# One added 32-row gather on GpSimd, and one wait taken from a VectorE cast, in a DLRM tower on one core

## The chip, the cores and the metric

The kernel runs on one core of one Trainium2 chip. A time is the device time of one execution in microseconds (us). The kernel before took 154.57 us in the median of three runs (154.05, 154.57 and 155.55).

The engines are named as in the profile: PE is TensorE (matrix multiplication, PEld its weight loads), DVE is VectorE, ACT is ScalarE, POOL is GpSimd, SP is SyncE. SPq and ACTq are instructions of SP and ACT that issue a DMA.

## The reference

For each of 512 samples, 32 embedding rows of 256 numbers are looked up, one in each of 32 tables (1000, 1250 or 12500 rows). All pairs of the 32 rows are multiplied, and three dense layers follow:

```python
e = jnp.stack([tbl_0[ids[:, 0]], tbl_1[ids[:, 1]], ..., tbl_31[ids[:, 31]]], axis=1)
dots = jnp.einsum('bnd,bmd->bnm', e, e)          # then only the pairs i < j
h = jnp.concatenate([z, dense_ctx], axis=1)      # 496 products and 16 dense values
h = jnp.maximum(h @ W_top1 + b_top1, 0.0)        # 512 x 512
h = jnp.maximum(h @ W_top2 + b_top2, 0.0)        # 512 x 256
y = h @ W_top3                                   # 256 x 1
```

## The kernel before, in words

The program is written engine by engine, with every wait given by hand as a semaphore and a value; each engine runs its own list in order.

**Two ways of looking up.** Six of the 32 tables are loaded whole into the tile `front` (1000 rows of each, as 125 partitions by 8 pieces) and looked up by matrix products. For that, `spread_ids` (L408) multiplies the ids of four small tables (`ids_few_r`, 4 x 512) by a spreading matrix (`spread_r`), so that each id stands on 125 partitions in a PSUM bank. Then, for each of 6 tables and each of 8 pieces, so 48 times: ACT rounds the piece to `small_hi` (L595, called from L681 and L682), DVE compares the spread ids with the piece's row numbers to make `one_hot` (L739) and forms the remainder `small_lo` (L748), and PE multiplies `one_hot` by both parts (L418). DVE does its list strictly in order: `one_hot`, then `small_lo`, which waits for ACT's `small_hi` of that piece; between them, in the first two pieces, it makes the remaining gather indices (L742, L728, L730).

The remaining rows come by gathers: POOL makes 103 of them (L396), one after the other, each of 128 rows of 1 KB into the tile `rows`, by indices `idx` and `idx_shared` that DVE adds up from `ids_sb` and `base_sb`. The first gather waits for the first sum, L801. One more group of 128 rows is read by SP, row by row, into `sp_rows` (L372).

**After the lookups** PE turns the gathered rows (L443, `turned`), ACT and DVE copy them into place, PE multiplies each sample's 32 rows with each other (L472 and L478, `gram`), and for each of 4 chunks of 128 samples the products are flipped (DVE L776, L781), packed (PE L489) and sent through the three layers (L498, L507, L514). The last chunk has lines of its own (L570, L576, L583, L589). Matmuls on a tile of zeros (L520, L530, `warm`) fill some of PE's waits.

**The start.** After a barrier, SP issues the loads of `ids_sb`, `ids_few` and `small_rows_sb`, then those of `front`: for the first table one DMA for its last partitions (L344) and four for two pieces each (L347). ACT issues the loads of `base_sb` and `spread_sb` and some others, and casts `spread_sb` to `spread_r`. DVE clears `warm`, sets `ones`, makes the first indices (L801) and casts `ids_few` to `ids_few_r` (L804). Before the cast stands the wait for `spread_ready`, the semaphore of ACT's cast; PE, ahead of L408, waits for both casts by itself.

Of the kernel before, what the change touches and what calls it, by code (L numbers as in the profile page):

```python
# [7 lines left out]
I32 = mybir.dt.int32  # L8
# [3 lines left out]
P = 128  # L12
QUAD = 32
# [7 lines left out]
def table_bases(rows):  # L21

    bases, at = [], 0
    for r in rows:
        bases.append(at)
        at += r
    return bases


def dlrm_tower(nc, ids, row_base, tables, ids_small, small_tables, small_rows, spread, dense_t, identity,  # L30
# [4 lines left out]
    D = tables.shape[1]  # L35
# [49 lines left out]
    with ExitStack() as ctx:  # L85
        def sb(name, shape, dt=F32):
            return ctx.enter_context(nc.sbuf_tensor(name, shape, dt))
# [4 lines left out]
        def sem(name):  # L92
            return ctx.enter_context(nc.semaphore(name))
# [28 lines left out]
        both = sb("both", [P, CHUNKS, F * HALF])  # L122
        sp_ids = sb("sp_ids", [1, P], I32)
        sp_rows = sb("sp_rows", [P, D])
        dense_sb = sb("dense_sb", [ND, BATCH])
        dense_turn = sb("dense_turn", [ND, CHUNKS, P])
        packed = sb("packed", [P, K1, P])
# [16 lines left out]
        rows_in = sem("rows_in")  # L144
        sp_ids_in = sem("sp_ids_in")
        sp_rows_in = sem("sp_rows_in")
        ids_odd_in = sem("ids_odd_in")
        ids_few_in = sem("ids_few_in")
        spread_in = sem("spread_in")
        spread_ready = sem("spread_ready")  # L150
# [80 lines left out]
        def table_rows(k, p0, p1, v0, v1):  # L231

            if k < SMALL:
                return small_tables[k, p0:p1, v0:v1, :]
            base = table_bases(GATHERED_ROWS)[EXTRA[k - SMALL]]
            whole = tables[base:base + VP * VC, :].rearrange("(p v) d -> p v d", v=VC)
            return whole[p0:p1, v0:v1, :]
# [100 lines left out]
        @block.sync  # L338
        def _(sp):
            sp.dma_start(ids_sb[:, :, :], ids).then_inc(ids_in, 16)  # L340
            sp.dma_start(ids_few[:, :], ids_small).then_inc(ids_few_in, 16)
            sp.dma_start(small_rows_sb[:, :], small_rows).then_inc(rows_in, 16)
            for k in range(LOOKUPS):
                sp.dma_start(small_sb[VE:, k, :, :], table_rows(k, VE, VP, 0, VC)).then_inc(small_rest_in[k], 16)  # L344
                for n in range(LOADS[k]):
                    pieces = slice(n * (VC // LOADS[k]), (n + 1) * (VC // LOADS[k]))
                    sp.dma_start(small_sb[0:VE, k, pieces, :], table_rows(k, 0, VE, pieces.start, pieces.stop)  # L347
                                 ).then_inc(small_in[k][n], 16)
                if k == 0:
                    sp.dma_start(dense_sb[:, :], dense_t).then_inc(dense_in, 16)  # L350
            for k0, ks, at, row, run in RUNS:
                src = w1_rows[row:row + run, :]
                sp.dma_start(w1_sb[at:at + run, k0:k0 + ks, :],
                             bass.AP(src.tensor, src.offset, [[H1, run], [(QUAD + JJ) * JJ * H1, ks], [1, H1]])
                             ).then_inc(weights_in, 16)
            sp.dma_start(w1_sb[P - ND:, K1 - 1, :], w1_dense).then_inc(weights_in, 16)
            sp.dma_start(w2_sb[:, :, :], w2.rearrange("(k p) n -> p k n", p=P)).then_inc(weights_in, 16)
            sp.dma_start(b1_sb[:, :], b1).then_inc(bias_in, 16)
            sp.dma_start(b2_sb[:, :], b2).then_inc(bias_in, 16)
            sp.dma_start(w3_sb[:, :], w3).then_inc(bias_in, 16)  # L360
            sp.wait_ge(sp_ids_in, 16)
            for f in range(FPG):
                field = FPG * (GPF - 1) + f
                base, count = table_bases(GATHERED_ROWS)[field], GATHERED_ROWS[field]
                table = tables[base:base + count, :]
                for b0 in range(0, QUAD, IDS_AT_ONCE):
                    at = f * QUAD + b0
                    _, its = nc.values_load_multi_w_load_instructions(
                        sp_ids[0:1, at:at + IDS_AT_ONCE], engines=[mybir.EngineType.SP], min_val=0, max_val=count - 1,
                        skip_runtime_bounds_check_because="every id is a row of its table")  # L370
                    for n in range(IDS_AT_ONCE):
                        sp.dma_start(sp_rows[at + n:at + n + 1, :], table[bass.ds(its[n], 1), :]  # L372
                                     ).then_inc(sp_rows_in, 16)
            sp.wait_ge(y_ready, CHUNKS)
            sp.dma_start(out, y[:, :]).then_inc(out_done, 16)
            sp.wait_ge(out_done, 16)

        @block.gpsimd
        def _(pool):
            for p in range(PAIRS):  # L380
                for n in range(GPP if p < PAIRS - 1 else GPP - 1):
                    if p == 0 and n in (0, GPF):
                        pool.wait_ge(idx_ready, 1 + n // GPF)
                        nc.gpsimd.nop(nofuse=True)
                    if p == 0 and n == SHARED:
                        pool.wait_ge(shared_ready, 2)
                        nc.gpsimd.nop(nofuse=True)
                    if p >= ROW_PAIRS and n in (0, GPF):
                        pool.wait_ge(turned_ready, (p - ROW_PAIRS) * UPP + (UPP if n else len(EVEN)))
                        nc.gpsimd.nop(nofuse=True)  # L390
                    if n == SHARED:
                        its = idx_shared[:, p:p + 1]
                    else:
                        j = 1 + n if n < SHARED else n - SHARED
                        its = idx[:, 2 * p + n // GPF, j:j + 1]
                    pool.indirect_dma_start(rows[:, p % ROW_PAIRS, n, :], None, tables,  # L396
                                            bass.IndirectOffsetOnAxis(its, 0)).then_inc(row_in[p % ROW_PAIRS][n], 16)
# [327 lines left out]
        def _(dve):  # L725
# [74 lines left out]
            dve.wait_ge(base_in, 16)  # L800
            nc.vector.tensor_tensor(idx[:, 0, :], ids_sb[:, 0, :], base_sb[:, :], ALU.add).then_inc(idx_ready, 1)  # L801
            dve.wait_ge(ids_few_in, 16)
            dve.wait_ge(spread_ready, 1)
            nc.vector.tensor_copy(ids_few_r[:, :], ids_few[:, :]).then_inc(ids_few_ready, 1)  # L804
            dve.wait_ge(rows_in, 16)
            split_small_table(0)
# [92 lines left out]
```

## Time and profile before

| what | us |
|---|---|
| median of three runs | 154.57 |
| the three runs | 154.05, 154.57, 155.55 |
| the profiled execution | 154.96 |
| its span, from the first to the last instruction | 153.2 |
| PE busy | 142.8 (93%) |
| POOL busy | 100.6 (66%) |
| DVE busy | 92.7 (61%) |
| ACT busy | 77.4 (51%) |

The busy times are of the profiled execution, and their shares are of its span. Instructions that only wait, branch or issue a DMA are not counted as busy; an indirect gather on POOL is. An engine's idle time costs something only where the chain of work that ends last passes through it.

### The profile page before, as it was taken

Reading aid. Unit: us, or ns where it says so; the run is one execution under the profiler, and the core shown is the slowest. Engines: PE = TensorE matmul, PEld = TensorE weight load, DVE = VectorE, ACT = ScalarE, POOL = GpSimd, SP = SyncE. Lnnn points to the kernel's source line nnn. Section 1 sums busy time; section 2 is a strip of 40 time slices with the busy share of each in tenths; the row PEclk is TensorE's granted clock in tenths of the full one; section 3 lists DMA queues with packets and bytes.
Section 4 is the critical chain, followed back from the end, with each engine's and each line's share of the span. In section 5 each row is a group of like instructions: output and inputs, shape, how many; then the busy total and the mean of one; then the engine's idle time right before and its main releaser. Section 6 shows DMA issues by size and latency. Waiting matters only on the chain.

```text
span 153.2 us, 5890 instructions
## 1 busy us (share of the span) xinstructions
PE 142.8 (93%) x2359; PEld 116.1 (76%) x2359; DVE 92.7 (61%) x205; ACT 77.4 (51%) x205; POOL 100.6 (66%) x107
## 2 busy tenths in 40 slices
PE   5899999999999999999999999999995999788694
PEld 4588666876686667888888888879893998767592
DVE  1799999999999965566692223952409041223711
ACT  5244766766575616667674245771617154254110
POOL 0777777777777777777777777777777777720000
PEclk9999999999999999999999999999999599999999
DMA  3899999999997897544334333343344333320000
GB/s 68 252 221 217 228 239 227 251 234 246 258 245 202 208 200 182 167 116 116 109 113 115 105 108 109 104 117 105 111 112 113 111 110 108 116 77 4 4 0 5
DMA packets 9805, 21.96 MB, mean 143 GB/s; under 512 B 3530, under 2 KB 4302, under 8 KB 9699
## 3 DMA queue, kind: packets, MB, share of 16 engines
q0 software_dynamic: 4944, 13.51, 33.9%
q1 hardware_dynamic: 4233, 7.96, 21.7%
q8 instruction: 19, 0.31, 0.9%
q10 hardware_dynamic: 600, 0.11, 0.4%
q14 instruction: 9, 0.07, 0.2%
HBM read 21.56 MB, written 0.00 MB: 141 GB/s over the span
## 4 chain that ended last, share of the span: by engine, by line
PE 87%; ACT 5%; DVE 3%; issue 2%; ACTq 1%; DVEq 0%
PE gram L418 16%; PE turned L418 15%; PE gram L472 14%; PE turned L443 12%; PE p L498 8%; PE gram L478 6%; PE p L507 4%; ACT front L595 3%; PE turned L576 2%; PE spare L520 2%; PE turned L408 1%; DVE front L776 1%; PE gram L530 1%; PE gram L583 1%; PE p L514 1%
## 5 line engine op out<-in xcount | busy, mean ns | idle before, releaser
L396 POOL DMA_INDIRECT rows<-tables,idx x95 | 92.6, 975 | 32.1 <-issue 27.7
L758 DVE COPY front<-turned 128x256 f32<-128x256 f32 (+1 forms) x56 | 22.3, 401 | 30.1 <-PE turned L443 28.1
L595 ACT ACTIVATE front<-turned 128x256 f32<-128x256 f32 (+1 forms) x56 | 21.6, 390 | 26.9 <-PE turned L443 25.6
L595 ACT ACTIVATE small_hi<-front 125x256 fp32r<-125x256 f32 x48 | 19.8, 424 | 16.3 <-PE turned L418 8.6
L443 PE MATMUL turned<-ident,rows 64*128 64x64 f32 x412 | 24.5, 236 | 1.0 <-ACT front L595 0.9
L739 DVE TENSOR_SCALAR one_hot<-turned,small_rows_sb 125x512 fp32r<-125x512 f32 x32 | 23.7, 740 | 1.0 <-PE turned L408 1.0
L472 PE MATMUL gram<-front 128*64 128x64 f32 x576 | 24.0, 236 | 0.0
L443 PEld LDWEIGHTS turned<-ident,rows 64*128 64x128 f32 x412 | 17.1, 138 | 6.5 <-ACT front L595 1.8
L472 PEld LDWEIGHTS gram<-front 128*64 128x64 f32 x576 | 20.4, 147 | 1.9 <-issue 0.2
L748 DVE TENSOR_TENSOR small_lo<-front,small_hi 125x256 fp32r<-125x256 f32 x48 | 19.7, 410 | 0.0
L418 PE MATMUL gram<-one_hot,small_hi 125*128 125x512 f32 x48 | 16.7, 428 | 0.0
L418 PE MATMUL turned<-one_hot,small_hi 125*128 125x512 f32 x48 | 15.7, 409 | 0.0
L418 PE MATMUL turned<-one_hot,small_lo 125*128 125x512 f32 x48 | 15.3, 402 | 0.0
L418 PE MATMUL gram<-one_hot,small_lo 125*128 125x512 f32 x48 | 15.0, 394 | 0.0
L498 PE MATMUL p<-packed,w_sb 128*128 128x128 f32 x96 | 13.1, 285 | 0.2
L595 ACT ACTIVATE front<-gram 32x256 f32<-32x256 f32 (+1 forms) x25 | 8.7, 349 | 9.0 <-PE gram L472 7.0
L478 PE MATMUL gram<-front 128*32 128x32 f32 x896 | 12.1, 199 | 1.1 <-ACT front L595 1.1
L498 PEld LDWEIGHTS p<-packed,w_sb 128*128 128x128 f32 x96 | 11.4, 191 | 0.8 <-ACT packed L595 0.5
L478 PEld LDWEIGHTS gram<-front 128*32 128x32 f32 x896 | 9.8, 111 | 2.7 <-ACT front L595 1.3
L418 PEld LDWEIGHTS gram<-one_hot,small_hi 125*128 125x128 f32 x48 | 7.2, 188 | 5.6 <-DVE small_lo L748 5.6
L418 PEld LDWEIGHTS turned<-one_hot,small_lo 125*128 125x128 f32 x48 | 9.3, 194 | 2.1
L418 PEld LDWEIGHTS turned<-one_hot,small_hi 125*128 125x128 f32 x48 | 9.0, 198 | 2.4 <-DVE small_lo L748 0.4
(72 smaller groups left out, 143.0 us busy)
## 6 DMA issues: line engine op xcount, KB each, us to landing
front<-small_tables SPq DMA_DIRECT2D x6, 448.0 KB, 16.0
sp_rows<-tables SPq DMA_DIRECT2D x128, 1.0 KB
front<-tables SPq DMA_DIRECT2D x4, 448.0 KB, 30.6
rows<-tables,idx POOLq DMA_INDIRECT x95, 5.9
front<-small_tables SPq DMA_DIRECT2D x4, 224.0 KB, 5.0
w_sb<-w SPq DMA_DIRECT2D x1, 512.0 KB
w_sb<-w_pairs SPq DMA_DIRECT2D x9, 48.0 KB
front<-small_tables SPq DMA_DIRECT2D x4, 104.0 KB
```

What stands on the lines that cost most here:

```text
L396: pool.indirect_dma_start(rows[:, p % ROW_PAIRS, n, :], None, tables, bass.IndirectOffsetOnAxis(its, 0)).then_inc(row_in[p % ROW_PAIRS][n] ...
L418: last = nc.tensor.matmul(lookup_bank(k, kd), operand[:, piece % HOT_SLOTS, kd * P:(kd + 1) * P], one_hot[:, piece % HOT_SLOTS, :], start= ...
L443: last = nc.tensor.transpose(bank.rearrange("p (f k b) -> p f k b", k=KD, b=QUAD)[:, :, kd, :], its_rows[its, kd * P:(kd + 1) * P], ident[ ...
L472: last = nc.tensor.matmul(gram[HP * c:HP * (c + 1), first_bank(g), tile, :], its, its, start=(kd == 0), stop=(kd == KD - 1))
L478: last = nc.tensor.matmul(narrow_bank(g, q)[QUAD * n:QUAD * (n + 1), t, :], its, its, start=(kd == 0), stop=(kd == KD - 1))
L498: last = nc.tensor.matmul(p1[:, n, :], w1_sb[:, k, n * P:(n + 1) * P], packed[:, k, :], start=(k == 0), stop=(k == K1 - 1))
L507: last = nc.tensor.matmul(p1[:, n, :], w2_sb[:, k, n * P:(n + 1) * P], h1[:, k, :], start=(k == 0), stop=(k == N1 - 1))
L520: nc.tensor.matmul(spare[:, 0:2, :].rearrange("p n b -> p (n b)"), warm[:, 0:P], warm[:, :], start=True, stop=True)
L595: return nc.scalar.activation(dst, src, ACT.Copy)
L739: nc.vector.tensor_scalar(one_hot[:, piece % HOT_SLOTS, :], ids_bank(k), small_rows_sb[:, v:v + 1], None, ALU.is_equal)
L748: nc.vector.tensor_tensor(small_lo[:, piece % HOT_SLOTS, :], small_sb[:, k, v, :], small_hi[:, piece % HOT_SLOTS, :].bitcast(F32), ALU.sub ...
L758: nc.vector.tensor_copy(gathered_half(p, i, 1), turned_half(p, i, 1)).then_inc(parts_dve, 1)
```

## The change

POOL gets two instructions ahead of its first gather: it sets a small index tile to zero, waits for that with a semaphore, and makes a gather of 32 rows (row 0 of the tables, 32 times) into a tile `unread`, which nothing reads. SP waits for the landing of that gather before it reads `sp_ids` (this wait stands in front of L372's group). On DVE, the cast to `ids_few_r` no longer waits for `spread_ready`; PE's own wait for `spread_ready` is unchanged. No other instruction is moved. Two tiles are added in the on-chip memory.

```diff
@@ tiles and semaphores
+        idx_zero = sb("idx_zero", [P, 1], I32)
+        unread = sb("unread", [P, D])
...
+        zero_ready = sem("zero_ready")
+        unread_in = sem("unread_in")
@@ SP
             sp.dma_start(w3_sb[:, :], w3).then_inc(bias_in, 16)
+            sp.wait_ge(unread_in, 16)
             sp.wait_ge(sp_ids_in, 16)
@@ POOL
         def _(pool):
+            nc.gpsimd.memset(idx_zero[:, :], 0).then_inc(zero_ready, 1)
+            pool.wait_ge(zero_ready, 1)
+            nc.gpsimd.nop(nofuse=True)
+            pool.indirect_dma_start(unread[0:QUAD, :], None, tables, bass.IndirectOffsetOnAxis(idx_zero[0:QUAD, :], 0)
+                                    ).then_inc(unread_in, 16)
             for p in range(PAIRS):
@@ DVE
             dve.wait_ge(ids_few_in, 16)
-            dve.wait_ge(spread_ready, 1)
             nc.vector.tensor_copy(ids_few_r[:, :], ids_few[:, :]).then_inc(ids_few_ready, 1)
```

## Rows read from the trace of the kernel before

**Rows 1.** The page: busy time, clock, and the chain that ended last.

```profile
PE 142.8 (93%) x2359; PEld 116.1 (76%) x2359; DVE 92.7 (61%) x205; ACT 77.4 (51%) x205; POOL 100.6 (66%) x107
PE 87%; ACT 5%; DVE 3%; issue 2%; ACTq 1%; DVEq 0%
```

**Rows 2.** Timeline, first 7 us: start, length, instruction, [idle time before it <- its releaser].

```profile
0.75 0.42 SPq L340 DMA_DIRECT2D ids_sb<-ids  x1
...
2.87 0.17 DVE L801 TENSOR_TENSOR idx<-ids_sb,base_sb 128x7 int32<-128x7 int32 x1 [1.59 <-DMA ids_sb<-ids]
...
3.22 0.60 ACT L595 ACTIVATE spread_r<-spread_sb 4x500 fp32r<-4x500 f32 x1
...
3.92 0.47 DVE L804 CAST ids_few_r<-ids_few 4x512 fp32r<-4x512 int32 x1 [0.88 <-ACT spread_r L595]
3.94 1.08 POOL L396 DMA_INDIRECT rows<-tables,idx  x1 [3.48 <-DVE idx L801]
...
4.53 1.18 PE L408 MATMUL turned<-ids_few_r,spread_r 4*125 4x512 f32 x2 [1.26 <-DVE ids_few_r L804]
...
5.32 0.95 POOL L396 DMA_INDIRECT rows<-tables,idx  x1 [0.30 <-issue]
5.40 0.75 DVE L739 TENSOR_SCALAR one_hot<-turned,small_rows_sb 125x512 fp32r<-125x512 f32 x1 [1.01 <-PE turned L408]
...
6.07 0.25 DVE L742 TENSOR_TENSOR idx<-ids_sb,base_sb 128x105 int32<-128x105 int32 x1
...
6.24 0.42 DVE L748 TENSOR_TENSOR small_lo<-front,small_hi 125x256 fp32r<-125x256 f32 x1
```

**Rows 3.** Groups of DVE, 5.4 to 55.5 us: count | busy us, mean ns | idle before.

```profile
L739 DVE TENSOR_SCALAR one_hot<-turned,small_rows_sb 125x512 fp32r<-125x512 f32 x32 | 23.7, 740 | 1.0 <-PE turned L408 1.0
L748 DVE TENSOR_TENSOR small_lo<-front,small_hi 125x256 fp32r<-125x256 f32 x48 | 19.7, 410 | 0.0
```

**Rows 4.** Timeline, the end of the lookups.

```profile
55.16 0.41 DVE L748 TENSOR_TENSOR small_lo<-front,small_hi 125x256 fp32r<-125x256 f32 x1
56.85 1.17 ACT L595 ACTIVATE looked_up<-gram 128x512 f32<-128x512 f32 x1 [4.55 <-PE gram L418]
```

**Rows 5.** Timeline of ACT, 5.70 to 6.05 us: its first piece.

```profile
5.79 0.42 ACT L595 ACTIVATE small_hi<-front 125x256 fp32r<-125x256 f32 x1 [1.97 <-DMA front<-small_tables]
```

**Rows 6.** Groups of POOL from 3.9 us on, and its longest and last gather.

```profile
L396 POOL DMA_INDIRECT rows<-tables,idx x95 | 92.6, 975 | 32.1 <-issue 27.7 <-DVE idx L801 3.5 <-PE turned L443 0.6
...
14.37 1.41 POOL L396 DMA_INDIRECT rows<-tables,idx  x1 [0.30 <-issue]
...
134.45 0.94 POOL L396 DMA_INDIRECT rows<-tables,idx  x1 [0.30 <-issue]
```

**Rows 7.** Gathers issued from 120 to 130 us: issue to landing.

```profile
DMA to landing us min/median/max: 3.8/3.9/4.0
```

**Rows 8.** Timeline of PE: the last gathered rows are turned.

```profile
139.04 0.59 PE L443 MATMUL turned<-ident,rows 64*128 64x64 f32 x12
```

**Rows 9.** DMA queues, 6.6 to 10.0 us: packets, MB, share of engines (q0: POOL's).

```profile
q1 hardware_dynamic: 292, 0.69, 77.6%
q0 software_dynamic: 48, 0.13, 17.8%
```

**Rows 10.** DMA queues, 5.0 to 6.6 us.

```profile
q1 hardware_dynamic: 202, 0.37, 66.7%
q10 hardware_dynamic: 146, 0.05, 13.8%
```

**Rows 11.** The first load of `front` by two pieces (issued at 2.33): issue to landing.

```profile
DMA to landing us min/median/max: 3.4/3.4/3.4
```

**Rows 12.** DMA queues, 4.0 to 5.8 us.

```profile
q1 hardware_dynamic: 201, 0.36, 71.5%
q10 hardware_dynamic: 135, 0.03, 8.8%
```

**Rows 13.** Timeline of PE around its wait at 118 us.

```profile
112.77 2.08 PE L472 MATMUL gram<-front 128*64 128x64 f32 x64
...
118.70 0.68 PE L489 MATMUL p<-ident,both 128*128 128x128 f32 x4 [1.08 <-DVE both L781]
119.31 3.57 PE L472 MATMUL gram<-front 128*64 128x64 f32 x64
```

**Rows 14.** Stretch 120 to 122 us: busy by engine, granted clock, DMA share, GB/s.

```profile
120.00:122.00 2.00, 2.00 (x43) 2.00 (x42) 0.00 (x0) 0.01 (x1) 1.39 (x3) 0.50 0.40 119
```

## The prediction, made before the changed kernel had run

> **What bounds the kernel now.** I read the page first. PE is busy for 93% of the span and carries 87% of the chain that ended last [rows 1], so a change of POOL and DVE at the start counts only as far as it moves what PE waits for. Next comes the timeline of the first 7 us, for what releases what. VectorE's cast (L804) starts at 3.92, released by ACT's cast, which ended at 3.82; PE's id products (L408) start at 4.53, released by the cast; VectorE's first `one_hot` starts at 5.40, released by them; POOL's first gather starts at 3.94 though its indices were ready at 2.87 + 0.17 = 3.04 [rows 2]. So both edits touch waits that exist. The question is whether what follows would come earlier with them.
>
> The third view, the groups of VectorE, answers most of it. From 5.40 to the end of the lookups VectorE has no idle time beside the one of 1.01 us before its first `one_hot`: 0.0 before 48 `small_lo` [rows 3]. The last `small_lo` ends at 55.57, and 1.28 us later, at 56.85, ACT starts to copy the last lookup out, after 4.55 us of waiting [rows 4]. VectorE's own list therefore sets the end of the lookups, and PE's later stages hang on that end. What the change is worth is what it does to the start of this unbroken list.
>
> **The cast without its wait.** It can start between 3.04, when L801 is done, and 3.92, when `ids_few` had certainly landed [rows 2]; the trace has no row for that landing. PE still waits for ACT's `spread_r`, done at 3.82; with the 0.14 us that lay between the end of the cast (4.39) and PE's start (4.53), it can start at 3.96 at the earliest, 0.57 earlier than now. I take 0.55, since `ids_few` was issued soon after `ids_sb`, which had landed by 2.87 [rows 2]. The first `one_hot` would then start at 4.85, and the index sum behind it (L742) 0.67 later, at 5.52, both lengths as now.
>
> The next entry in VectorE's list is the first `small_lo`, and it needs ACT's `small_hi` of the same piece. ACT starts that at 5.79, having waited 1.97 us for a DMA, and ends at 6.21 [rows 5]. `small_lo` started at 6.24 [rows 2], 0.03 after that. Today the two arrive together: VectorE's own list would have let it start at 6.24 too, 0.17 behind L742. With the change VectorE would be ready at 5.69 and stand for half a microsecond until 6.21 to 6.24. Of the 0.55 us, the lookups get **0 to 0.03 us**; I count 0.02. A wait for ACT, behind it for a DMA, takes the place of the wait for PE. PE's filler products and first lookups run earlier by 0.55, which gives nothing, because PE then waits longer for VectorE.
>
> **The gather nobody reads, on POOL.** Gathers take 0.975 us in the mean and 0.30 between them [rows 6], the first one 1.08 [rows 2]. The added one fits into the 3.48 us in which POOL waits for indices: from the barrier (SP issues its first DMA at 0.75) it has until 3.04. With some 0.2 for the clearing of the indices and its wait, it starts at about 1.0; if the 0.90 us from the indices' end to the first gather recur before it, at 1.9. With a length of 0.95 to 1.08 it ends between 1.95 and 3.0. The first real gather then starts somewhere between 3.34 (indices plus 0.30) and, as now, 3.94. So POOL's 103 gathers come 0 to 0.6 us earlier. POOL never stops after that: of its idle time of 32.1, 27.7 us are the 0.30 between gathers and 0.6 a wait for PE [rows 6].
>
> Does anyone wait for the gathers? The last is issued at 134.45; those issued from 120 to 130 landed 3.8 to 4.0 us after their issue [rows 7], so it lands near 138.4. PE takes up the last rows no earlier than 139.04 [rows 8]. There are 0.6 us to spare already, so an earlier gather gives **0**. The cover works both ways: POOL could start up to 0.6 us later and still cost nothing. SP's new wait costs 0: SP reaches it behind the last weight load, more than 50 us after the landing.
>
> **Its 32 rows on the DMA engines.** The added transfer has one price on the path. The first real gather, 48 packets and 0.13 MB, took 17.8% of 3.4 us, or 0.60 us of all 16 engines [rows 9]. A quarter of its rows makes 0.15 us. When? POOL's issue of that gather ended at 5.02 [rows 2], its queue has no packet from 5.0 to 6.6 [rows 10], so packets follow the issue by 1.6 us or a little more. Those of the added gather would then run between 3.5 and 5.0, in the time in which the first two pieces of `front` come in: these were issued at 2.33 and landed 3.4 us later, at 5.73 [rows 11], and ACT, and now VectorE too, waits for exactly that landing. From 4.0 to 5.8 the two other queues fill 80.3% of the engines' time [rows 12], so part of the 0.15 finds free engines. The cost is **0 to 0.15 us**, and I take the middle, 0.08.
>
> The Trainium skill speaks against the change here: "DMA: Bandwidth & Descriptors", section "Queues, rings and completion order", says that each DMA engine takes turns, packet by packet, between the queues that have work, so the added packets would not stand behind the table's. The rows agree as far as they go: q0 moved its packets while q1 was busy for 77.6% of the time [rows 9]. By that rule the sum takes the upper end, +0.15; if the packets went behind the table's, it takes 0.
>
> **The sum.** Against the profiled execution's 154.96 us (span 153.2): -0.02 for the cast, 0 for POOL and SP, +0.08 for the packets, so 155.02. That execution lies 0.39 above the median of the runs shown; against the median, 154.57 + 0.06 = **154.6 us**. The forecast is no change, with a range of its own from 154.5 to 154.8 (-0.03 to +0.15, plus rounding). What a measurement can tell from no change is about 1%, 1.5 us.
>
> **Rivals.**
>
> *The first pieces land later, and the kernel is slower.* The earlier start brings the real gathers forward too. If the first of them also gets packets in before the table's pieces have landed, its 0.60 us stand in front of them beside the 0.15. From the first delay of that landing beyond 5.73, every microsecond goes straight into VectorE's list, which has no slack behind it [rows 3]. Price: +0.75, so 155.3 us. For it: the tie at 6.21 to 6.24. Against it: a start at 3.34 ends near 4.3, and with 1.6 us of lag its packets begin at 5.9, after the landing. Chance 12%.
>
> *The start does move the end, and the kernel is faster.* If the first piece is in place sooner than the trace says (the 1.97 us wait of ACT could be shorter in other executions), up to 0.55 of the cast's gain arrives: 154.0 us. For it: the cast lies on the chain that ended last. Against it: nothing in the change brings a table load forward. Chance 10%.
>
> *The first gather on POOL is slow by itself, for code that must come in.* Then the added gather pays it. The trace bounds this: the first gather cost at most 0.90 us of delay and 0.13 more in length [rows 2], and even the longest of all, 1.41 [rows 6], would be over by 1.0 + 0.90 + 1.41 = 3.31; the first real gather could then start at 3.6. That leaves the time at 154.6. Only a start after 3.94 + 0.6 = 4.54 would reach the end. The Trainium skill, "GPSIMD Engine Reference", section "Instruction dispatch", gives about 6 us for the first call of a freshly loaded GpSimd kernel; by that estimate the tail would move by some 3 us, to 158. The first gather of the trace shows no such time. Chance 2%.
>
> *PE's clock falls at another place, or not at all.* After PE's wait of 1.08 us at 118.7, 64 products of L472 took 3.57 us, where the same 64 took 2.08 at 112.77 [rows 13]; the granted clock there is 0.50, the lower of its two levels, 1.2 GHz [rows 14]. If small shifts of timing spare the kernel that, it gains 1.49, 153.1 us; if another of PE's waits falls in with such a stretch, it loses as much, 156.1. Neither is this change's doing. Chance 4% each way.
>
> **How the numbers follow.** The forecast of no change has 68%. The range is 153.7 to 155.4 us: from below the rival with the earlier start to above the one with the later landing, with some room for the spread of runs (154.05 to 155.55); it leaves out the clock, the slow first gather and little else. Faster by over 1% (under 153.0) could come from the clock together with the earlier start: 5%. Slower by over 1% (over 156.1): the clock's other side, the slow first gather, and the later landing where it is worse than priced, 7%. Within 1%: 88%.
>
> **What would show it.** In the profile of the changed kernel: the cast starts well before 3.9 and PE's L408 near 4.0; the first `one_hot` near 4.85; then a new idle time of about half a microsecond on VectorE before its first `small_lo`, released by ACT, with that `small_lo` at 6.2 to 6.4; the last `small_lo` ends within 0.2 of 55.57. POOL's first real gather starts between 3.3 and 3.9, its last lies as much before 134.45, and the turning of the last rows stays where it was. I am wrong if the first `small_hi` starts well away from 5.79, or if the first real gather starts after 4.54.

## The result: 0.55% faster

The changed kernel takes 153.54 us in the median of 20 runs (152.66 to 155.67), the kernel before 154.50 us in 20 runs beside it. The ratio is 0.9945 [0.9922, 0.9969]. So the change makes the kernel faster by 0.55%, less than the 1% that the prediction counted as a difference, but the interval does not hold 1, and 153.54 lies 0.16 us below the predicted range. The forecast was +0.06 us on the median; what came is -0.85 (0.0055 x 154.50). The ratios, here and below, leave out executions more than 1.5% longer than the fastest of the same kernel (three of these 20 of the changed kernel, up to four of twelve below); the medians of a kernel's runs hold all of them.

The profiled execution of the changed kernel took 153.21 us, its span 151.4. First two parts of its page, in answer to [rows 1, 3, 6]: busy time, the chain that ended last, and two groups (count | busy us, mean ns | idle before). In this kernel the gathers are L407, VectorE's `small_lo` L759, the turning of the gathered rows L454.

```profile
PE 141.9 (94%) x2359; PEld 116.0 (77%) x2359; DVE 92.7 (61%) x205; ACT 77.2 (51%) x205; POOL 101.6 (67%) x109
PE 87%; ACT 5%; DVE 3%; issue 2%; ACTq 1%; DVEq 0%
L407 POOL DMA_INDIRECT rows<-tables,idx x95 | 92.5, 974 | 29.7 <-issue 27.4
L759 DVE TENSOR_TENSOR small_lo<-front,small_hi 125x256 fp32r<-125x256 f32 x48 | 19.7, 411 | 0.4 <-ACT small_hi L606 0.4
```

The shares of the chain are those of before. VectorE now has 0.4 us of idle time before a `small_lo`, where it had 0.0: the wait for ACT that the prediction expected.

The timeline of the changed kernel, in answer to [rows 2, 4, 5, 6, 8, 13] (start, length, instruction, [idle time before it <- its releaser]):

```profile
0.75 0.10 POOL L386 MEMSET idx_zero<- 128x1 int32 x1 [0.29 <-POOLq L902]
...
1.77 1.01 POOL L389 DMA_INDIRECT unread<-tables,idx_zero  x1 [0.92 <-POOL idx_zero L386]
...
2.83 0.17 DVE L812 TENSOR_TENSOR idx<-ids_sb,base_sb 128x7 int32<-128x7 int32 x1 [1.54 <-DMA ids_sb<-ids]
...
3.27 0.41 DVE L814 CAST ids_few_r<-ids_few 4x512 fp32r<-4x512 int32 x1 [0.27 <-DMA ids_few<-ids_small]
3.80 0.96 POOL L407 DMA_INDIRECT rows<-tables,idx  x1 [1.02 <-DVE idx L812]
...
3.87 1.21 PE L419 MATMUL turned<-ids_few_r,spread_r 4*125 4x512 f32 x2 [0.59 <-ACT spread_r L606]
4.77 0.75 DVE L750 TENSOR_SCALAR one_hot<-turned,small_rows_sb 125x512 fp32r<-125x512 f32 x1 [1.08 <-PE turned L419]
...
5.64 0.72 ACT L606 ACTIVATE small_hi<-front 125x256 fp32r<-125x256 f32 x2 [1.83 <-DMA front<-small_tables]
6.09 0.42 DVE L759 TENSOR_TENSOR small_lo<-front,small_hi 125x256 fp32r<-125x256 f32 x1 [0.40 <-ACT small_hi L606]
...
54.96 0.41 DVE L759 TENSOR_TENSOR small_lo<-front,small_hi 125x256 fp32r<-125x256 f32 x1
56.65 1.12 ACT L606 ACTIVATE looked_up<-gram 128x512 f32<-128x512 f32 x1 [4.55 <-PE gram L429]
...
118.78 0.66 PE L500 MATMUL p<-ident,both 128*128 128x128 f32 x4 [1.08 <-DVE both L792]
119.36 2.09 PE L483 MATMUL gram<-front 128*64 128x64 f32 x64
...
134.25 0.94 POOL L407 DMA_INDIRECT rows<-tables,idx  x1 [0.30 <-issue]
...
137.28 0.59 PE L454 MATMUL turned<-ident,rows 64*128 64x64 f32 x12
```

The start went as predicted: cast at 3.27, first `one_hot` at 4.77, first real gather at 3.80, first `small_lo` at 6.09 behind a wait for ACT, last one 0.20 us earlier than before. But PE takes up the last gathered rows at 137.28, and before at 139.04. Most of these 1.76 us is not the change: in the profile of before the 64 products after PE's wait at 118 us took 3.57 us [rows 13], here the same 64 take 2.09. The stretch's row (busy by engine, granted clock, DMA share, GB/s), in answer to [rows 14], and the landings of the gathers issued from 120 to 130 us, in answer to [rows 7]:

```profile
120.00:122.00 2.00, 2.00 (x60) 1.86 (x57) 0.49 (x2) 0.56 (x3) 1.39 (x3) 1.00 0.36 109
```

```profile
DMA to landing us min/median/max: 2.7/2.7/2.8
```

The granted clock is 1.00 here (2.4 GHz), where it was 0.50. Both kernels have executions with this fall of the clock and without it: by the mean granted clock of each execution in the ratios (1.0 without, about 0.989 with), 37 of 124 of before are without, and 10 of 25 of the changed kernel. So the two profiles differ by something that the change does not decide, and the 0.55% has to be sought by experiments. The landings differ as well: 2.7 to 2.8 us here, 3.8 to 4.0 before. The profile tells the landing of a part of the gathers only: of this stretch four here, two in before.

### The profile page after: what moved, and what is told of

The parts are those of the page before. It is cut to its first block, busy times and chain, and to the rows that moved or that the text cites. A ratio compares the mean times of both kernels' runs of the same rounds, so it can differ in the third digit from the quotient of the medians.

```text
span 151.4 us, 5893 instructions
## 1 busy us (share of the span) xinstructions
PE 141.9 (94%) x2359; PEld 116.0 (77%) x2359; DVE 92.7 (61%) x205; ACT 77.2 (51%) x205; POOL 101.6 (67%) x109
## 4 chain that ended last, share of the span: by engine, by line
PE 87%; ACT 5%; DVE 3%; issue 2%; ACTq 1%; DVEq 0%
PE turned L429 16%; PE gram L429 15%; PE gram L483 14%; PE turned L454 12%; PE p L509 8%; PE gram L489 6%; PE p L518 4%; ACT front L606 3%; PE turned L587 2%; PE spare L531 2%; PE turned L419 1%; DVE front L787 1%; PE gram L541 1%; PE gram L594 1%; PE p L525 1%
## 5 line engine op out<-in xcount | busy, mean ns | idle before, releaser
L407 POOL DMA_INDIRECT rows<-tables,idx x95 | 92.5, 974 | 29.7 <-issue 27.4
L454 PE MATMUL turned<-ident,rows 64*128 64x64 f32 x412 | 24.5, 236 | 1.0 <-ACT front L606 0.8
L483 PE MATMUL gram<-front 128*64 128x64 f32 x576 | 22.5, 226 | 0.0
L454 PEld LDWEIGHTS turned<-ident,rows 64*128 64x128 f32 x412 | 17.2, 138 | 6.4 <-ACT front L606 1.7
L483 PEld LDWEIGHTS gram<-front 128*64 128x64 f32 x576 | 18.9, 137 | 1.9 <-issue 0.2
L759 DVE TENSOR_TENSOR small_lo<-front,small_hi 125x256 fp32r<-125x256 f32 x48 | 19.7, 411 | 0.4 <-ACT small_hi L606 0.4
L429 PE MATMUL turned<-one_hot,small_hi 125*128 125x512 f32 x48 | 16.3, 423 | 0.0
L429 PE MATMUL gram<-one_hot,small_hi 125*128 125x512 f32 x48 | 16.2, 418 | 0.0
```

What stands on the lines that cost most here:

```text
L429: last = nc.tensor.matmul(lookup_bank(k, kd), operand[:, piece % HOT_SLOTS, kd * P:(kd + 1) * P], one_hot[:, piece % HOT_SLOTS, :], start= ...
L454: last = nc.tensor.transpose(bank.rearrange("p (f k b) -> p f k b", k=KD, b=QUAD)[:, :, kd, :], its_rows[its, kd * P:(kd + 1) * P], ident[ ...
L483: last = nc.tensor.matmul(gram[HP * c:HP * (c + 1), first_bank(g), tile, :], its, its, start=(kd == 0), stop=(kd == KD - 1))
L759: nc.vector.tensor_tensor(small_lo[:, piece % HOT_SLOTS, :], small_sb[:, k, v, :], small_hi[:, piece % HOT_SLOTS, :].bitcast(F32), ALU.sub ...
```

## Experiments

All kernels of one part ran on the same chip beside 35 runs of the kernel before (median 153.98, 154.28, 154.52 and 153.77 us in the four parts), 12 runs each. Times are medians, ratios are to that kernel before.

The expectations speak of theories. A: VectorE's list of lookups starts earlier, so the cast's edit gives the gain. B: only the fall of the clock differs between the runs. C, later called P: at the end PE waits for the chain of gathers, which the added gather brings forward.

### One part of the change at a time

**The cast alone**, in two rounds of runs:

```diff
             dve.wait_ge(ids_few_in, 16)
-            dve.wait_ge(spread_ready, 1)
```

> Only VectorE's wait for ACT's cast is taken out; GpSimd has no added gather. Theory A (VectorE's unbroken list now starts when the first load of front has landed, often earlier than the 6.24 us of before): nearly the whole gain is here, ratio to before 0.993 to 0.997, the first small_lo starts at 5.7 to 6.2 with an idle time released by ACT before it, and the last small_lo ends as much earlier. Theory C (the earlier start of the gathers is what helped): ratio 0.999 to 1.001. Theory B (only PE's clock after its wait at 118 us differs between the runs, by chance): ratio anywhere between 0.99 and 1.01, while the end of the lookups moves by less than 0.2 us and the rest of the difference lies behind 118 us.

> The cast alone, a second time. Theory P: ratio 0.998 to 1.001, and the last gather is issued at the time of before, 134.3 to 134.8. Theory A: 0.993 to 0.997.

Measured: 153.96 us, 0.9985 [0.995, 1.002]; and 154.0 us, 0.9988 [0.9949, 1.0026]. No difference by either interval. The first of the two traces has no fall of the clock and shows what stands at the end instead; timeline of this kernel, PE and POOL:

```profile
134.39 0.95 POOL L396 DMA_INDIRECT rows<-tables,idx  x1 [0.30 <-issue]
...
136.77 0.46 PE L443 MATMUL turned<-ident,rows 64*128 64x64 f32 x8
138.59 0.34 PE L443 MATMUL turned<-ident,rows 64*128 64x64 f32 x4 [1.36 <-DMA rows<-tables,idx]
```

And its chain of waits (start, us, what):

```profile
133.14 0.95 POOL rows L396
134.09 0.30 issue
134.39 4.07 DMA rows<-tables,idx
138.46 0.14 issue
138.59 0.47 PE turned L443 x8
```

PE is ready at 138.59 - 1.36 = 137.23 and stands until the last gather lands, 4.07 us after its issue. In this execution the gathers set the end, and an earlier start of them is worth up to 1.36 us. In the second trace, also without the fall, the last gather (134.53) is in place when PE comes for it, with the last four of twelve products that start at 137.61; these four start at 137.91, so its landing took 3.4 us or less. So this wait is there in some executions and absent in others.

**The added gather alone**: the changed kernel with the cast's wait put back.

```diff
             dve.wait_ge(ids_few_in, 16)
+            dve.wait_ge(spread_ready, 1)
```

> Only the 32-row gather nobody reads is added; VectorE's cast waits for ACT's as before. Theory A: ratio 0.999 to 1.001, the first small_lo at 6.2 to 6.4, the last gather's issue 0.1 to 0.6 us earlier with nobody waiting for it. Theory C: ratio 0.993 to 0.997, and some wait of PE in the last 20 us is shorter. Theory B: as in the run with the cast alone.

> The gather alone, a second time, to tell the two parts apart with twice the runs. Theory P (the end waits for the chain of gathers, which the added gather brings forward by 0.4 to 0.7 us): ratio 0.994 to 0.998. Theory A (the cast counts): 0.999 to 1.001.

Measured: 153.55 us, 0.9952 [0.9915, 0.999]; and 154.38 us, 0.9978 [0.9938, 1.0017]. The first is a difference, the second alone is not. Timeline of the first of these kernels:

```profile
3.73 0.97 POOL L407 DMA_INDIRECT rows<-tables,idx  x1 [0.95 <-DVE idx L812]
...
6.27 0.72 ACT L606 ACTIVATE small_hi<-front 125x256 fp32r<-125x256 f32 x2 [2.46 <-DMA front<-small_tables]
...
6.72 0.42 DVE L759 TENSOR_TENSOR small_lo<-front,small_hi 125x256 fp32r<-125x256 f32 x1 [0.46 <-ACT small_hi L606]
...
55.77 0.41 DVE L759 TENSOR_TENSOR small_lo<-front,small_hi 125x256 fp32r<-125x256 f32 x1
```

In this execution (154.46 us) VectorE's list started 0.48 us later than in before and ended 0.61 later [rows 2, 4]. So the added gather by itself does not bring the lookups forward; the execution is one with the fall of the clock and no shorter than the median of those of before (154.12), so this trace does not show the gain either.

The profiled execution of the second round took 155.85 us. Its timeline:

```profile
7.55 0.72 ACT L606 ACTIVATE small_hi<-front 125x256 fp32r<-125x256 f32 x2 [3.70 <-DMA front<-small_tables]
```

The first load of the table landed 5.2 us after its issue (3.4 in before [rows 11]), ACT's first piece starts 1.76 us later than before, and the copy of the last lookup starts at 58.51, 1.66 later than before [rows 4]. This is the mechanism of the prediction's first rival, at more than the 0.75 us set down there.

**The whole change once more**, in the third part:

> The whole change a second time, on the same chip as its parts. Theory P: as the gather alone, 0.994 to 0.998. If the parts add up: below the gather alone by what the cast alone gives.

Measured: 154.33 us, 0.9944 [0.9901, 0.9988], the ratio of the result again. The medians of all runs lie only 0.19 us apart (154.33 and 154.52).

### The clock held up

Six filler products ahead of the packing of the third chunk, in before and in the changed kernel, so that PE's wait at 118 us is short:

```diff
                         if (g, n) == PACKS[c]:
+                            if c == 2:
+                                keep_warm(6)
                             pack(c)
```

> The kernel before with six filler products (about 1 us) in PE's wait ahead of the third chunk's packing at 118 us. Theory B: PE's clock does not fall there any more, so executions that had 3.57 us for the 64 products behind that wait have 2.0; the median falls to about 153.3, ratio 0.990 to 0.994, and the spread of the runs shrinks. Theory A: the fall of the clock is not what separates the two kernels; ratio between 0.992 and 1.000, for as many runs as had the fall.

> The changed kernel with the same six fillers. Theory A: it stays 0.3 to 0.8 us faster than the kernel before with the fillers, since the lookups still end earlier. Theory B: both filled kernels have the same time within 0.2 us, the whole gain having been the clock.

Measured: 153.38 us, 0.9984 [0.995, 1.0017], and 153.5 us, 0.9975 [0.9944, 1.0006]. All but one of the 23 runs of the two in the ratios had the full clock. Timeline of the filled kernel before:

```profile
118.78 0.66 PE L489 MATMUL p<-ident,both 128*128 128x128 f32 x4 [0.18 <-DVE both L783]
```

The wait is 0.18 us instead of 1.08. The fall costs PE 1.49 us [rows 13], and 18 of 32 runs of before in this part have it; nearly all are spared it here, and the time falls by 0.16% (0.25 us), by the interval not at all. The fillers may cost something themselves. Between before and changed this pair shows no difference (153.38 and 153.5). The theory of the gathers would want one, since with the full clock PE should wait for them; the profiled execution of the filled kernel before has no such wait, though its last gather was issued at 134.76. This speaks against the theory. The fillers change PE's own list in both kernels, so the pair does not settle it.

### One gather fewer, one more

If the gathers end the kernel, one of them fewer is worth something; if PE's list does, nothing. One gather left out of 103 (its rows are then not the right ones) and PE's wait for it adapted:

```diff
                         its = idx[:, 2 * p + n // GPF, j:j + 1]
+                    if (p, n) == (PAIRS - 1, 0):
+                        continue
```

One more, of 128 rows into a tile that nothing reads, ahead of a gather halfway; SP waits for it before it stores the result:

```diff
+                    if (p, n) == (4, 3):
+                        pool.indirect_dma_start(extra[:, :], None, tables, ...).then_inc(extra_in, 16)
                     pool.indirect_dma_start(rows[:, p...
```

> The kernel before with one gather left out near the end (the first of the last pair of groups; PE reads the rows that an earlier pair left in that buffer, so 128 rows are not the right ones). GpSimd is done 1.25 us earlier. Theory P (at the end PE and the gathers arrive together, and in many executions PE waits for the last gather): ratio to before 0.994 to 0.998, the long executions without a fall of PE's clock disappear, and no wait of PE for gathered rows is left. Theory A (only VectorE's list counts): ratio 0.999 to 1.001.

> The changed kernel with the same gather left out. With the gathers out of the way, what is left between this one and the kernel before with one gather less is the cast alone. Theory P: the two are within 0.3 us. Theory A: this one is 0.4 to 0.9 us faster.

> The kernel before with one more gather of 128 rows, into a tile that nobody reads, in the middle (ahead of the fourth gather of the fifth pair). GpSimd is done 1.25 us later. Theory P: 0.7 to 1.3 us slower, ratio 1.004 to 1.009, with a wait of PE for gathered rows near 137 us. Theory A, and the reserve of 0.6 us that the prediction read from the trace: 0 to 0.6 us slower.

> The changed kernel with the same gather more. GpSimd sets the end in nearly every execution. Theory P: faster than the kernel before with one gather more by what the added gather at the start brings the chain of gathers forward, 0.2 to 0.7 us. Theory A: as much faster as without the additional gather, by 0.4 to 0.9, and not through the gathers.

Measured: before with one fewer 153.97 us, 0.9956 [0.9916, 0.9996]; before with one more 155.03 us, 1.0047 [1.0002, 1.0091]. The kernel before answers to a gather at both ends, by 0.44% and 0.47%, about 0.7 us for a step of 1.25 us; both intervals only just leave out 1. With a reserve of 0.6 us in every execution one more would cost 0.65, as it does, but one fewer would give nothing. One fewer in the kernel before gives about as much as the change does. In the trace of one more, an execution with the fall, the expected wait of PE does not appear. The changed kernel: one fewer 153.65 us, 0.9963 [0.9923, 1.0004] to before; one more 154.8 us, 1.0025 [0.9989, 1.0061]. One fewer is no faster than the changed kernel itself (0.9945 in the result), and hardly different from before with one fewer (0.9956): once a gather is gone, the change shows no worth any more. That is what the theory of the gathers expected, within wide intervals.

### An earlier first table

The first table in eight DMAs of one piece, instead of four of two, brings ACT's first piece forward. This relieves the lookups and leaves the gathers as they are:

```diff
-LOADS = (4,) + (2,) ...
+LOADS = (8,) + (2,) ...
```

> The changed kernel with the first table loaded by eight DMAs of one piece each in place of four of two, so that the first piece is there sooner. The list of VectorE, which waits for it for 0.3 to 0.7 us in the changed kernel, starts earlier, at 5.7 to 6.0, and the end of the lookups with it by 0.2 to 0.4 us. Theory P: where PE's clock stays up, the gathers set the end, and the gain is below 0.2 us; ratio to before 0.993 to 0.998, as the changed kernel. Theory A: 0.2 to 0.4 us faster than the changed kernel in all executions.

> The kernel before with eight loads for the first table. Its list starts at 6.2 whatever the load does, unless the load is late: ratio 0.998 to 1.001, and the first small_lo at 6.2.

Measured: with the change 154.47 us, 0.9953 [0.9912, 0.9994], so no better than the changed kernel itself; before with eight loads 154.06 us, 1.0013 [0.9979, 1.0047]. Timeline of the changed kernel with eight loads:

```profile
5.75 0.42 DVE L759 TENSOR_TENSOR small_lo<-front,small_hi 125x256 fp32r<-125x256 f32 x1
...
54.69 0.41 DVE L759 TENSOR_TENSOR small_lo<-front,small_hi 125x256 fp32r<-125x256 f32 x1
...
134.19 0.94 POOL L407 DMA_INDIRECT rows<-tables,idx  x1 [0.30 <-issue]
...
136.55 0.47 PE L454 MATMUL turned<-ident,rows 64*128 64x64 f32 x8
139.28 0.34 PE L454 MATMUL turned<-ident,rows 64*128 64x64 f32 x4 [2.26 <-DMA rows<-tables,idx]
```

It has an early end of the lookups (54.69 + 0.41, against 55.57 in before [rows 4]), and PE gives it all back: 2.26 us of waiting for the last gather, by the chain of waits 4.95 us after its issue. The clock stays up at 120 us here and falls behind that wait; stretches of this kernel, in the form of [rows 14]:

```profile
120.00:123.00 3.00, 3.00 (x53) 2.68 (x50) 1.60 (x4) 1.99 (x6) 2.08 (x4) 1.00 0.36 99
140.00:144.00 4.00, 3.64 (x136) 3.16 (x136) 2.12 (x5) 0.45 (x2) 0.00 (x0) 0.62 0.02 4
```

The granted clock is 1.00 in the first stretch and 0.62 in the mean of the second. By its mean over the execution this run counts as one with the fall (0.989). In before with eight loads ACT has its first piece at 5.08, yet VectorE's first `small_lo` starts at 6.25, as in before: its own list holds it, as the prediction's 6.24 said.

**Eight loads and one gather fewer** (with the same rows left out) is meant to take both limits away:

> The changed kernel with eight loads of one piece for the first table, and with one gather near the end left out (128 rows are then those of an earlier pair). Theory P: the wait of PE for the last gather, 2.26 us in the trace with eight loads, disappears, the earlier end of the lookups (54.7 against 55.0 to 55.3) reaches the end of the kernel, and it is the fastest of all, ratio 0.985 to 0.991. Theory A: like the one with eight loads, 0.993 to 0.998.

> The kernel before with the same eight loads and one gather less. VectorE's first small_lo cannot start before 6.2, since its list waits for ACT's cast. If the cast counts once the first load and the gathers are out of the way: 0.3 to 0.5 us slower than the changed kernel so treated, the lookups ending near 55.1. If it does not: equal to it within 0.1.

Measured: with the change 152.95 us, 0.9913 [0.9871, 0.9956], just outside what was expected; without it 152.66 us, 0.9943 [0.9898, 0.9988]. The intervals overlap, and the medians of all runs go the other way. The second kernel had more runs with the full clock (8 of 11, against 6 of 10), which the last table of this section parts. Timelines, with the change and then without:

```profile
5.31 0.42 ACT L608 ACTIVATE small_hi<-front 125x256 fp32r<-125x256 f32 x1 [1.47 <-DMA front<-small_tables]
5.76 0.42 DVE L761 TENSOR_TENSOR small_lo<-front,small_hi 125x256 fp32r<-125x256 f32 x1
...
54.77 0.42 DVE L761 TENSOR_TENSOR small_lo<-front,small_hi 125x256 fp32r<-125x256 f32 x1
```

```profile
5.08 0.92 ACT L597 ACTIVATE small_hi<-front 125x256 fp32r<-125x256 f32 x2 [1.27 <-DMA front<-small_tables]
...
6.18 0.42 DVE L750 TENSOR_TENSOR small_lo<-front,small_hi 125x256 fp32r<-125x256 f32 x1
...
55.05 0.41 DVE L750 TENSOR_TENSOR small_lo<-front,small_hi 125x256 fp32r<-125x256 f32 x1
```

Here VectorE's list starts 0.42 us earlier with the change (6.18 to 5.76) and ends 0.27 earlier. The medians of the runs with the full clock are 151.81 (six) and 152.45 (eight), 0.64 apart, those with the fall 153.25 and 153.78, 0.53 apart: the way the cast's edit would have it, though more than the 0.27, and from few runs. The two kernels differ by the added gather as well. So it is likely, but not shown, that the cast's edit has a worth of its own once an earlier first table and a shorter chain of gathers let it through.

**A gather behind the last one.** In the two traces in which PE waits, the last gather lands late (4.07 and 4.95 us, where those issued from 120 to 130 us whose landing the same traces tell took 2.7 to 3.3). To see whether it lands sooner when another follows it, the changed kernel with eight loads got one more unread gather at the very end:

```diff
+            pool.indirect_dma_start(trail[:, :], None, tables, ...).then_inc(trail_in, 16)
```

> The changed kernel with eight loads and one more gather that nobody reads behind the last one. If the last gather lands late (4.2 and 5.0 us after its issue where PE waited for it, 2.7 to 2.9 for most gathers before it) because nothing follows it on GpSimd, it now lands after 2.7 to 3.3, PE's wait at the end falls below 0.7, and the ratio is 0.988 to 0.993. If the lateness comes from elsewhere: as with eight loads, 0.993 to 0.998, with a wait of 1 to 2.3 us.

Measured: 153.88 us, 1.0027 [0.9985, 1.0068], slower than either expectation. It does not help, and its profiled execution had the fall of the clock near 119 us, so that PE came late and no wait shows. Why a last gather lands late stays open.

### Executions with and without the fall of the clock

Each run comes with its mean granted clock, so the runs in the ratios can be parted into those with the full clock and those with a fall. The mean does not tell where the fall was. In nine of the ten profiled executions with 0.989 it is at 118.5 to 120.8 us, where it costs PE 1.49 us [rows 13]; in the changed kernel with eight loads it is at 140.9, behind PE's wait for the last gather. So the right column can hold executions in which the gathers set the end. Medians in us (number of runs), and the difference to the kernel before in the same part:

```
                                   full clock           with the fall
part 1  before                     153.53 (14)          154.12 (18)
        the cast alone             153.32 (5)   -0.21   154.25 (7)   +0.13
        the added gather alone     153.24 (6)   -0.29   154.46 (3)   +0.34
        before, fillers            153.34 (11)  -0.19   154.96 (1)   +0.84
        changed, fillers           153.47 (11)  -0.06   (0)
part 2  before                     153.62 (5)           154.13 (25)
        one gather fewer           152.99 (4)   -0.63   154.07 (8)   -0.06
        one gather more            155.03 (4)   +1.41   154.55 (6)   +0.42
        changed, one fewer         152.65 (6)   -0.97   154.44 (5)   +0.31
        changed, one more          154.19 (1)   +0.57   154.71 (9)   +0.58
part 3  before                     154.52 (7)           154.41 (24)
        the cast alone             153.53 (3)   -0.99   154.07 (8)   -0.34
        the added gather alone     153.35 (3)   -1.17   154.38 (6)   -0.03
        the changed kernel         153.03 (3)   -1.49   154.25 (5)   -0.16
        changed, eight             152.94 (2)   -1.58   154.20 (7)   -0.21
part 4  before                     153.20 (11)          153.82 (20)
        before, eight, one fewer   152.45 (8)   -0.75   153.78 (3)   -0.04
        changed, eight, one fewer  151.81 (6)   -1.39   153.25 (4)   -0.57
        before, eight              153.43 (2)   +0.23   154.12 (10)  +0.30
        changed, eight, one behind 153.18 (1)   -0.02   153.88 (10)  +0.06
```

Three things are to be seen. In before the two groups lie 0.6, 0.5, -0.1 and 0.6 us apart, not 1.49: most of what PE gains with the full clock the kernel does not get. In part 2 a gather of 1.25 us more costs 1.41 with the full clock and 0.42 with the fall; one fewer gives 0.63 and 0.06. So a reserve of about 0.8 us is there with the fall, near what the prediction read in such an execution, and by these groups it is gone without. And what the changes give, they give above all with the full clock. The cast alone does so too in part 3, from three runs; but the full-clock median of before there (154.52) is 0.9 us or more above that of the other parts, so the differences of that part are too large. The groups are small, and the sizes are rough.

## Why the prediction was wrong

**The cast: right in its mechanism, as far as shown.** The prediction said that a wait for ACT, behind it for a DMA, would take the place of the wait for PE, and that 0 to 0.03 us of the 0.55 would arrive. The changed kernel shows the wait (0.40 before the `small_lo` at 6.09), and the cast alone is worth nothing within its intervals. The start of `small_lo` follows ACT's start by 0.45 us wherever VectorE waits (5.64 to 6.09, 6.27 to 6.72); that ACT's start shifts from execution to execution, as the second rival assumed, is true: 5.43 to 5.98 in six traces without the added gather (two-piece loads).

**The packets of the added gather: the upper end and more.** Predicted 0 to 0.15 us, 0.08 taken. ACT's first piece starts at a median of 5.76 in the six traces without the added gather (two-piece loads), and of 5.94 in five with it (5.64 to 6.27); in two more with it, the second round of the added gather alone and the changed kernel with one gather more, it starts at 7.55 and 7.67. With eight loads it is 5.08 and 5.08 without and 5.19 to 5.31 with it. Without these two that is 0.1 to 0.2 us later in both groups, one profiled execution per kernel. From 4.0 to 5.8 us the queue of the tables (q1) moved 0.32 to 0.39 MB in the six traces without the added gather ([rows 12]: 0.36) and 0.17 to 0.29 in the seven with it; the changed kernel's queues in that stretch, in the form of [rows 12]:

```profile
q1 hardware_dynamic: 161, 0.29, 61.1%
q0 software_dynamic: 32, 0.03, 10.6%
```

The 32 packets of q0 are those of the added gather; in the second round of the changed kernel 17 of them take 52.3% of the 1.8 us of all 16 engines, 0.94 us, where the prediction set all 32 at 0.15 us. By the rule that the prediction cited, the Trainium skill, "DMA: Bandwidth & Descriptors", section "Queues, rings and completion order", the sum takes the upper end; the traces agree in that q0's packets run among the table's. So the added gather costs the lookups at least what it was feared to, and the kernel is faster all the same. The two late executions took 155.85 and 156.4 us, and the ratios do not hold them. None of the eight traces without the added gather has so late a load, but that the kernel before never has it is not shown.

**The code load: did not come.** The added gather took 1.01 us, the real one behind it 0.96. The about 6 us that the Trainium skill, "GPSIMD Engine Reference", section "Instruction dispatch", gives for the first call of a freshly loaded kernel show nowhere in the trace.

**The failed step: "Does anyone wait for the gathers?"** The prediction set the added gather's worth for POOL at 0 because the last gather lands near 138.4 and PE takes up the last rows no earlier than 139.04, so "There are 0.6 us to spare already". Three rows made up that reserve, all from one execution, and the landing in it is that of two gathers. In that execution PE was late by the clock's fall: 3.57 instead of 2.08 us [rows 13]. The prediction saw the fall and priced it as a rival of its own (±1.49), but never put it together with the reserve: take 1.49 from 139.04, and PE comes at 137.55, 0.85 before the landing it had worked out. (Read more closely, the last gather is taken up by the last four of the twelve products at 139.04, which start at 139.34; that makes the reserve 0.9 us, and still less than the 1.49.)

What the runs showed in its place: whether there is a reserve changes from execution to execution, with the clock and with the landing. In the three traces without the fall that have before's 103 gathers and no others (the cast alone twice, the fillers in before), PE is ready for the last gather 2.8 to 3.4 us after its issue; in the two with the fall (before with four loads and with eight) 4.9 and 4.6 us after. A landing of 2.7 us is just early enough in all of them; a landing of 3.8 to 4.1 is late wherever the fall is missing, and in the cast alone PE stood 1.36 us for one of 4.07. The executions without a fall are three in ten of before's; no profile of the kernel before in such an execution was taken. One gather fewer points the same way: 0.06 us with the fall, 0.63 without.

**What the change does through it.** It brings the chain of gathers forward. In the two profiles the first real gather starts 0.14 us earlier (3.94 to 3.80) and takes 0.12 less (1.08 to 0.96), and the last is issued at 134.25 instead of 134.45. Over all traces (with 1.25 us per gather set off where one is missing or added) the last issue is at 134.42 in the mean of eight without the added gather and at 133.99 in the mean of ten with it: 0.43 us. Half of that, 0.22, is there at the second gather already; the rest has come by the eleventh (0.49), in the stretch of the first lookups, for a reason that no run shows. The measured gain is 0.85 us [0.48, 1.21] for both parts (0.9945 [0.9922, 0.9969] of 154.50), and 0.34 to 0.74 for the gather alone in its two rounds. An advance of 0.43 us can give 0.43 at most, and only where PE waits for the gathers; a whole gather fewer, 1.25 us, gave the kernel before 0.68 (0.44%). So the size fits the gather alone and lies just under the interval of the whole change. That the gathers are the path is shown by PE's waits in two traces and, narrowly, by one gather fewer and one more; that they account for all of the 0.55% is argued, and the fillers speak against it. How it parts between gather and cast is not settled: the cast by itself shows nothing within its intervals, and neither the gather alone nor the whole stands clear of the other.

**The rivals and the tell-tales.** The second rival had the sign and nearly the time (154.0) but another cause, an earlier end of the lookups: this end moved from 56.85 to 56.65 in the two profiles, and over the traces with two-piece loads not at all (ACT's copy of the last lookup starts at 56.78 to 57.01 without the added gather, at 56.65 to 57.48 with it, and at 58.51 and 58.73 in the two late ones). The signs by which the prediction would know itself wrong (the first `small_hi` away from 5.79, the first gather after 4.54) did not occur in the profile of the changed kernel; the first did in the two late executions, which were slower, not faster. They all watched the start; the step that failed lies at the end, and nothing but "the turning of the last rows stays where it was" watched that.

## What to carry to other kernels

A reserve read from one execution holds for that execution: before an edit of a second chain is priced at 0, ask how early the first chain can be, with its clock at full and its gaps closed, and take the reserve from there. A chain that runs from the first microseconds to the last without a stop, here 103 gathers of about 1.25 us, carries to its end what is won at its start. The cheapest test of such a reserve is one step of the chain fewer and one more: if both move the time, some executions have none.

## What the runs showed of the hardware that was not expected

- A gather of 32 rows holds POOL as long as one of 128: 1.01 us against a mean of 0.97.
- The first gather of the program costs POOL a little extra, 1.08 us where the first real gather behind an unread one takes 0.96 or 0.97; it starts 0.90 us after its indices without one before it, 0.80 with.
- The landing of a gather, where the profile tells it, is mostly 2.7 to 2.8 us after its issue near the end of the kernel. Single ones take longer: 3.8 and 4.0 in before [rows 7], 4.6 for the gather issued at 130.13 in the kernel with one behind the last, 4.07 and 4.95 for the last gather of the two executions in which PE waited for it.
- A gather of 32 rows at the start slows the load of a table on another queue: 0.17 to 0.29 MB from 4.0 to 5.8 us instead of 0.32 to 0.39.
- PE has gaps of 0.2 to 0.8 us that wait for nothing the profile shows, ahead of products of the second layer, in some executions and not in others. Timeline of the kernel before:

```profile
111.23 1.61 PE L507 MATMUL p<-h,w_sb 128*128 128x128 f32 x13 [0.23 <-issue]
...
132.23 1.16 PE L507 MATMUL p<-h,w_sb 128*128 128x128 f32 x9 [0.77 <-issue]
```

  In the profile of the cast alone that waited for the last gather, neither is there. In the two without the fall in which PE did not wait (fillers in before, second round of the cast) they add up to 0.53 and 0.91 us, in before to 1.00. So they can hide the wait for the gathers, as the clock's fall does.
